# A gated cross-attention and mixture-of-experts block: projections as native fp32 products, the attention values copied by two engines, another order in the step

## The chip, the cores and the metric

One core of a Trainium2 chip runs the whole kernel. The metric is the device time of the program in microseconds (us), median over runs.

## What is computed

`x` is 128 x 64 x 128 (8192 tokens of 128 values), the context 128 x 64 x 96, all fp32. H = 16 heads of DH = 64, E = 14 experts, F = 256.

```python
xn = layer_norm(_layernorm(x), g_x, b_x);  cn = layer_norm(ctx_768, g_c, b_c)
q, k, v = heads(xn @ Wq), heads(cn @ Wk), heads(cn @ Wv)      # Wq 128x1024, Wk and Wv 96x1024
attn = softmax(einsum('bhid,bhjd->bhij', q, k) / 8)
out = merge(einsum('bhij,bhjd->bhid', attn, v))
x = x + tanh(g_xattn) * (out @ Wo)                            # Wo 1024x128
h = _layernorm(x)
e = argmax(h @ router_w);  w = softmax(h @ router_w)[e]
x = x + tanh(g_ffn) * w * (gelu(h @ w1[e] + b1[e]) @ w2[e] + b2[e])
```

## The kernel before

The attention part runs over 32 groups of 256 tokens (GT), each group two steps of one pair of sequences (128 tokens): `Plan(u, k)` counts them, g = 2u + k//2 is the group, s = 4u + k the step, k even or odd the half of a group. `run` unrolls u = 0, 1 and the last two and loops over the rest. The work is a pipeline written out by hand: in one group's two steps TensorE makes the projections of the next group (`job` 0 to 11), the scores of this one, the probabilities' transposes of the pair before, the value sums of two pairs before and the output projection of the group before; the routing of older groups runs beside it. Each engine has its own `step(p)` in which the order of its calls is the order of its queue; semaphores join them. Part two, the routed FFN over 80 tiles of 128 rows (`ffn_run`), starts when all groups are through.

A projection is a sum of three products. The weights are split at the start into a part rounded to the float32r type and the rest (`Wq_h`, `Wq_l` and so on: ScalarE's `high`, VectorE's `low`), the normalised inputs in each odd step into `XT_h`, `XT_l`, `CT_h`, `CT_l` by four POOL instructions (`split_in`, L463 to L467, from `xf` and `cf` that VectorE's `prep` wrote), and the attention's values into `OT_h` (ScalarE, `values_high`, L603, 128x1024) and `OT_l` (VectorE, `values_low`, L1074). TensorE's `split3` (L740 to L742) then adds h·h, h·l and l·h in PSUM. Jobs 0 to 3 make Q and 4, 7, 8, 9 make K, two products of 256 columns each; jobs 5, 6, 10, 11 make V, one product of 512 columns each. They alternate between two PSUM banks, so job n waits for ScalarE's copy of job n - 2 (`s_jobev`). `out_proj` (L845 to L849) is 24 matmuls of 256 columns into psM, the bank that the transposes and the router use in turn (`misc_free`).

The scores (L799) and the value sums (L821) are 32 native fp32 matmuls of 64 x 64 a step, the transposes (L836), the router (L881) and the FFN (L973, L983) native fp32 too. A softmax goes: scores, VectorE's maximum (L1046) and difference (L1053), ScalarE's exp (L616), VectorE's sums (L1061, L1066), POOL's normalising product (L450), TensorE's transposes, ScalarE's copies (L610), the value sums a step later.

In odd steps POOL's `send` writes the routed rows of an older group to their places in HBM with two indirect scatters (L486); it waits for VectorE's `weight` (L1134 to L1138). In even steps POOL's `roots` makes the reciprocal roots for the layer norms, from VectorE's `means_in` and `means_x2`. SP issues the input loads two groups ahead of the norms that use them.

Of the kernel before, what the change touches and what calls it, by code (L numbers as in the profile page):

```python
# [33 lines left out]
P = 128  # L34
# [12 lines left out]
def gated_block_kernel(nc, x, ctx768, g_xattn, g_ffn, g_x, b_x, g_c, b_c, Wq, Wk, Wv, Wo,  # L47
# [25 lines left out]
    with ExitStack() as stack:  # L73
# [10 lines left out]
        Wq_h, Wq_l = sb("Wq_h", [P, INNER], F32R), sb("Wq_l", [P, INNER], F32R)  # L84
        Wk_h, Wk_l = sb("Wk_h", [C, INNER], F32R), sb("Wk_l", [C, INNER], F32R)
        Wv_h, Wv_l = sb("Wv_h", [C, INNER], F32R), sb("Wv_l", [C, INNER], F32R)
        Wo_h, Wo_l = sb("Wo_h", [P, M8, D], F32R), sb("Wo_l", [P, M8, D], F32R)
# [21 lines left out]
        xf, cf = sb("xf", [P, GT]), sb("cf", [C, GT])  # L109
        XT_h, XT_l = sb("XT_h", [P, 2, GT], F32R), sb("XT_l", [P, 2, GT], F32R)  # L110
        CT_h, CT_l = sb("CT_h", [C, 2, GT], F32R), sb("CT_l", [C, 2, GT], F32R)
# [8 lines left out]
        OT_h, OT_l = sb("OT_h", [P, M8, GT], F32R), sb("OT_l", [P, M8, GT], F32R)  # L120
# [42 lines left out]
        HALF = M8 * GT  # L163
        raw_q, raw_k = QTf[:, HALF:HALF + INNER], QTf[0:C, HALF + INNER:HALF + 2 * INNER]
        raw_v, raw_o = Vf[0:C, HALF:HALF + INNER], Vf[:, HALF + INNER:HALF + 2 * INNER]
# [19 lines left out]
        s_raw = [sem(f"s_raw{i}") for i in range(4)]  # L185
# [3 lines left out]
        s_wh, s_wl = sem("s_wh"), sem("s_wl")  # L189
# [8 lines left out]
        s_hi, s_lo = sem("s_hi"), sem("s_lo")  # L198
# [5 lines left out]
        s_pv, s_oh, s_ol = sem("s_pv"), sem("s_oh"), sem("s_ol")  # L204
# [102 lines left out]
        def _(sp):  # L307
# [6 lines left out]
            for i, (w, raw) in enumerate(((Wq, raw_q), (Wk, raw_k), (Wv, raw_v))):  # L314
                sp.dma_start(raw, w).then_inc(s_raw[i], 16)
            sp.dma_start(raw_o.rearrange("p (m d) -> p m d", m=M8),
                         Wo.rearrange("(m p) d -> p m d", p=P)).then_inc(s_raw[3], 16)
# [59 lines left out]
        def _(pool):  # L377
# [75 lines left out]
            def split_in(p):  # L453

                g = p.group(-2)
                if g is None:
                    return
                par = p.par()

                pool.wait_ge(s_xf, 2 * (p.g + 3))  # L460
                if not (p.fixed and p.g < 0):
                    pool.wait_ge(s_job, 12 * (p.g + 1))
                pool.tensor_tensor(XT_h[:, par, :], xf[:, :], zero1[:, :].to_broadcast([P, GT]), ALU.add).then_inc(s_hi, 1)  # L463
                pool.tensor_tensor(CT_h[:, par, :], cf[:, :], zero1[0:C, :].to_broadcast([C, GT]), ALU.add).then_inc(s_hi, 1)
                pool.wait_ge(s_hi, 2 * (p.g + 3))
                pool.tensor_tensor(XT_l[:, par, :], xf[:, :], XT_h[:, par, :], ALU.subtract).then_inc(s_lo, 1)
                pool.tensor_tensor(CT_l[:, par, :], cf[:, :], CT_h[:, par, :], ALU.subtract).then_inc(s_lo, 1)  # L467

# [57 lines left out]
            split_in(Plan(-1, 2))  # L526
# [18 lines left out]
        def _(act):  # L545
# [7 lines left out]
            def weight_high(i, dst, raw):  # L553
                act.activation(dst, raw, ACT.Copy).then_inc(s_wh, 1)

# [40 lines left out]
            def values_high(p):  # L596

                s = p.pair(2)
                if s is None:
                    return  # L600
                act.wait_ge(s_pv, p.s - 1)
                dst = OT_h[:, :, (p.k % 2) * P:(p.k % 2 + 1) * P].rearrange("p m (b q) -> p b m q", b=2)
                act.activation(dst, psO[:, :].rearrange("p (b m q) -> p b m q", b=2, m=M8), ACT.Copy).then_inc(s_oh, 1)  # L603
# [27 lines left out]
            def route_exp(p):  # L631
                if p.group(3) is None:
# [4 lines left out]
            highs = ((Wq_h[:, :], raw_q), (Wk_h[:, :], raw_k), (Wv_h[:, :], raw_v),  # L637
                     (Wo_h[:, :, :].rearrange("p m d -> p (m d)"), raw_o))

            def high(i):  # L640
                act.wait_ge(s_raw[i], 16)
                weight_high(i, *highs[i])

            def step(p):
                if p.odd:
# [3 lines left out]
                    values_high(p)  # L649
                    probs_out(p, 0)  # L650
                    norm_T(p)
                    job(p, 10)
                    job(p, 11)
                    expo(p)
                    probs_out(p, 1)
                    attn_out(p)
                else:
                    norm_in(p)
                    values_high(p)
                    job(p, 0)  # L660
                    job(p, 1)
                    expo(p)
# [9 lines left out]
                    if p.fixed and p.s == 0:  # L672
                        high(3)
# [16 lines left out]
            high(0)  # L690
            act.wait_ge(s_xf, 1)
            act.activation(XT_h[:, 0, :], xf[:, :], ACT.Copy).then_inc(s_hi, 1)
            act.wait_ge(s_xf, 2)
            act.activation(CT_h[:, 0, :], cf[:, :], ACT.Copy).then_inc(s_hi, 1)
            high(1)
            high(2)
            for n in range(4):
# [635 lines left out]
```

## Time and profile before

| | |
|---|---|
| median of 3 runs | 895.0 us (894.57 to 899.9) |
| profiled execution | 900.65 us, its span 898.9 us |
| TensorE, matmuls | 776.1 us busy, 86% of the span |
| VectorE / ScalarE / POOL | 587.5 / 577.0 / 488.4 us busy |
| mean granted TensorE clock | 0.935 of full speed |

The attention part takes the span up to about 720 us, the FFN the rest. Busy shares are means over stages with different limits, so the attention part is read by itself. A native fp32 matmul leaves two pairs of records (weight load and matmul), a float32r matmul one pair; the dtype column says f32 for both. Records of float32r matmuls are told by their line.

### The profile page before, as it was taken

To read this page: it belongs to the slowest core of one execution; us is meant where nothing else is said; L and a number is where in the kernel's file an instruction comes from. 1 tells how busy PE (TensorE), PEld (TensorE's weight loads), DVE (VectorE), ACT (ScalarE), POOL (GpSimd) and SP (SyncE) were. 2 spreads that over 40 slices of the span, in tenths; PEclk is the share of its full clock that TensorE was granted. 3 is DMA by queue.
4 is the path that set the end of the run, shared out by engine and by line. 5 is a ranking of instruction groups with operands and counts; after the bars stand their busy time and mean duration, and the time that the engine had idled before them with its cause. 6 is when DMAs were issued, how large, how long until landed. Compare 5 with 4: busy or idle time off the path is not lost. (4 is left out here: it accounts for less than half of the span.)

```text
span 898.9 us, 34983 instructions
## 1 busy us (share of the span) xinstructions
PE 776.1 (86%) x12705; PEld 707.8 (79%) x12706; DVE 587.5 (65%) x1580; ACT 577.0 (64%) x1180; POOL 488.4 (54%) x1071
## 2 busy tenths in 40 slices
PE   6699999999999999999999999999996466677672
PEld 5488988988888888889988888888986355576562
DVE  4356777777777777777777777777775334445442
ACT  4567777777777777777777777777773133344341
POOL 2545566556656666655566556666555324544453
PEclk8989999999999999999999999999997578887886
DMA  4920011110000000101100000010000043333310
GB/s 113 279 59 19 18 37 36 38 34 28 28 28 28 28 28 28 40 29 37 34 28 28 28 28 28 28 33 27 21 26 14 24 122 108 105 96 95 95 53 0
DMA packets 50526, 43.90 MB, mean 49 GB/s; under 512 B 14633, under 2 KB 46027, under 8 KB 50475
## 3 DMA queue, kind: packets, MB, share of 16 engines
q1 hardware_dynamic: 43898, 30.53, 12.5%
q0 software_dynamic: 5632, 12.67, 4.0%
q8 instruction: 33, 0.54, 0.3%
q14 instruction: 19, 0.15, 0.1%
q10 hardware_dynamic: 944, 0.01, 0.1%
HBM read 28.55 MB, written 15.68 MB: 49 GB/s over the span
## 5 line engine op out<-in xcount | busy, mean ns | idle before, releaser
L450 POOL TENSOR_TENSOR probs<-probs,row_inv 128x1024 f32<-128x1024 f32 x64 | 122.0, 1907 | 53.5 <-DVE row_inv L1066 52.7
L570 ACT ACTIVATE KT<-psJ 128x512 f32<-128x512 f32 x128 | 76.2, 595 | 55.8 <-PE psJ L742 53.2
L799 PE MATMUL psS<-KT,QT 64*64 64x64 f32 x4096 | 90.9, 225 | 18.5 <-issue 12.8
L1061 DVE TENSOR_REDUCE row_sum<-probs 128x16 f32<-128x1024 f32 x64 | 77.8, 1215 | 40.2 <-ACT probs L616 40.2
L799 PEld LDWEIGHTS psS<-KT,QT 64*64 64x64 f32 x4096 | 75.6, 137 | 34.6 <-issue 30.5
L610 ACT ACTIVATE PTs<-psT 128x512 f32<-128x512 f32 x128 | 75.8, 592 | 37.5 <-PE psT L836 37.5
L1074 DVE TENSOR_TENSOR OT_l<-psO,OT_h 128x1024 fp32r<-128x1024 f32 x64 | 78.2, 1221 | 24.7 <-ACT OT_h L603 24.7
L570 ACT ACTIVATE V<-psJ 128x512 f32<-128x512 f32 x128 | 73.1, 598 | 25.3 <-PE psJ L742 21.8
L1046 DVE TENSOR_REDUCE row_max<-psS 128x16 f32<-128x1024 f32 x64 | 76.2, 1191 | 18.0 <-PE psS L799 18.0
L836 PE MATMUL psT<-ident,probs 128*128 128x128 f32 x512 | 79.9, 279 | 3.1 <-POOL probs L450 2.2
L616 ACT ACTIVATE probs<-probs 128x1024 f32<-128x1024 f32 x64 | 67.7, 1057 | 21.7 <-DVE probs L1053 21.1
L603 ACT ACTIVATE OT_h<-psO 128x1024 fp32r<-128x1024 f32 x64 | 65.6, 1025 | 24.5 <-PE psO L821 24.5
L740 PE MATMUL psJ<-XT_h,Wq_h 128*128 128x256 f32 x256 | 77.8, 304 | 3.1 <-ACT QT L570 3.1
L740 PE MATMUL psJ<-CT_h,Wk_h 96*128 96x256 f32 x256 | 77.9, 304 | 2.6 <-ACT QT L570 2.5
L1053 DVE TENSOR_TENSOR probs<-psS,row_max 128x1024 f32<-128x1024 f32 x64 | 78.0, 1219 | 1.1
L486 POOL DMA_INDIRECT rows_by_expert<-rows,place_i x64 | 64.6, 1009 | 25.5 <-issue 25.5
L570 ACT ACTIVATE QT<-psJ 128x512 f32<-128x512 f32 x128 | 75.3, 593 | 4.9 <-PE psJ L742 1.2
L821 PE MATMUL psO<-PTs,V 64*64 64x64 f32 x4096 | 75.2, 222 | 3.5 <-issue 2.0
L821 PEld LDWEIGHTS psO<-PTs,V 64*64 64x64 f32 x4096 | 67.5, 136 | 8.1 <-issue 4.0
L741 PE MATMUL psJ<-CT_l,Wk_h 96*128 96x256 f32 x256 | 72.7, 284 | 0.0
L742 PE MATMUL psJ<-CT_h,Wk_l 96*128 96x256 f32 x256 | 72.4, 283 | 0.0
L983 PE MATMUL psO<-w_sb,KT 128*128 x320 | 60.4, 321 | 13.5 <-ACT KT L718 7.8
(202 smaller groups left out, 2237.9 us busy)
## 6 DMA issues: line engine op xcount, KB each, us to landing
V<-rows_by_expert SPq DMA_DIRECT2D x40, 129.0 KB
QT<-rows_by_expert SPq DMA_DIRECT2D x40, 129.0 KB
x_in<-in_x_dram SPq DMA_DIRECT2D x32, 128.0 KB, 2.2
x_res<-in_x_dram SPq DMA_DIRECT2D x32, 128.0 KB, 2.1
c_in<-in_ctx_dram SPq DMA_DIRECT2D x32, 96.0 KB, 2.4
rows_by_expert<-pad_row SPq DMA_DIRECT2D x1, 1806.0 KB, 12.3
w_sb<-in_L_ffn_w_dram SPq DMA_DIRECT2D x1, 1792.0 KB, 8.9
rows_by_expert<-rows,place_i POOLq DMA_INDIRECT x64
```

Source lines behind the costliest of these rows:

```text
L450: pool.tensor_tensor(pr, pr, row_inv[:, p.k % 2, :].unsqueeze(2).to_broadcast([P, 16, SEQ]), ALU.mult).then_inc(s_norm, 1)
L570: act.activation(dst, psJ[n % 2][:, :], ACT.Copy).then_inc(s_jobev, 1)
L610: act.activation(PTs[:, (p.k - 1) % 2, half, :], psT[:, :], ACT.Copy).then_inc(s_ptev, 1)
L740: pe.matmul(outs, w_h, r_h, start=True, stop=False)
L741: pe.matmul(outs, w_h, r_l, start=False, stop=False)
L799: last = pe.matmul(psS[64 * c:64 * c + 64, col:col + SEQ], QT[part, p.par(), 2 * g + c, tok], KT[part, p.par(), 2 * g + c, tok], start=Tru ...
L821: last = pe.matmul(psO[64 * h:64 * h + 64, 512 * b + SEQ * m:512 * b + SEQ * m + SEQ], V[part, p.par(1), p.k % 2, head * DH:head * DH + DH ...
L836: last = pe.transpose(psT[:, P * g:P * g + P], src, ident[:, :])
L1046: dve.tensor_reduce(row_max[:, :], psS[:, :].rearrange("p (n k) -> p n k", k=SEQ), AX.X, ALU.max).then_inc(s_max, 1)
L1053: dve.tensor_tensor(probs[:, p.k % 2, :, :], psS[:, :].rearrange("p (n k) -> p n k", k=SEQ), row_max[:, :].unsqueeze(2).to_broadcast([P, 1 ...
L1061: dve.tensor_reduce(row_sum[:, :], pr, AX.X, ALU.add).then_inc(s_sum, 1)
L1074: dve.tensor_tensor(OT_l[:, :, cols].rearrange("p m (b q) -> p b m q", b=2), psO[:, :].rearrange("p (b m q) -> p b m q", b=2, m=M8), OT_h[ ...
```

## The change

All split tensors go. The weights are loaded straight into `Wq_sb`, `Wk_sb`, `Wv_sb`, `Wo_sb`; `prep` writes `XT` and `CT` itself; each projection is one native fp32 product a tile; the values are copied into `OT`, the first sequence's half by ScalarE and the second's by VectorE. The order of calls changes in the steps of TensorE, ScalarE and VectorE. The diff, cut to its core:

```diff
@@ gpsimd @@
-            def split_in(p):
...
             def step(p):
                 if p.odd:
-                    split_in(p)
                     send(p)
                     normalise(p)
...
@@ scalar @@
-            def values_high(p):
+            def values(p):
...
                 act.wait_ge(s_pv, p.s - 1)
-                act.activation(dst, psO[:, :].rearrange("p (b m q) -> p b m q", b=2, m=M8), ACT.Copy).then_inc(s_oh, 1)
+                act.activation(OT[:, :, at:at + SEQ], psO[:, 0:512].rearrange("p (m q) -> p m q", m=M8),
+                               ACT.Copy).then_inc(s_ot, 1)
...
             def step(p):
                 if p.odd:
                     job(p, 8)
                     norm_x2(p)
                     job(p, 9)
-                    values_high(p)
+                    values(p)
+                    norm_T(p)
+                    expo(p)
                     probs_out(p, 0)
-                    norm_T(p)
                     job(p, 10)
+                    probs_out(p, 1)
                     job(p, 11)
-                    expo(p)
-                    probs_out(p, 1)
                     attn_out(p)
                 else:
-                    norm_in(p)
-                    values_high(p)
                     job(p, 0)
                     job(p, 1)
-                    expo(p)
+                    norm_in(p)
+                    values(p)
                     job(p, 2)
                     job(p, 3)
                     probs_out(p, 0)
                     job(p, 4)
                     job(p, 5)
+                    expo(p)
                     route_exp(p)
+                    probs_out(p, 1)
                     job(p, 6)
-                    probs_out(p, 1)
                     job(p, 7)
...
@@ tensor @@
             def job(p, n):
-                    pe.wait_ge(s_lo, 2 * (p.g + 2))
+                    pe.wait_ge(s_xf, 2 * (p.g + 2))
...
-                        last = split3(bank[:, GT * i:GT * i + GT], w_h[:, cols], w_l[:, cols], r_h[:, par, :], r_l[:, par, :])
+                        last = pe.matmul(bank[:, GT * i:GT * i + GT], w[:, (m0 + i) * P:(m0 + i + 1) * P], src[:, par, :],
+                                         start=True, stop=True)
...
-                    last = split3(bank[:, :], CT_h[:, par, tok], CT_l[:, par, tok], Wv_h[:, cols], Wv_l[:, cols])
+                    last = pe.matmul(bank[:, :], CT[:, par, pr * P:pr * P + P], Wv_sb[:, 512 * h:512 * h + 512],
+                                     start=True, stop=True)
...
             def out_proj(p):
-                pe.wait_ge(s_oh, 2 * p.g)
+                pe.wait_ge(s_ot, 2 * p.g)
+                pe.wait_ge(s_otv, 2 * p.g)
                 for m in range(M8):
-                    pe.matmul(psM[:, 0:GT], Wo_h[:, m, :], OT_h[:, m, :], start=(m == 0), stop=False)
-                    pe.matmul(psM[:, 0:GT], Wo_l[:, m, :], OT_h[:, m, :], start=False, stop=False)
-                pe.wait_ge(s_ol, 2 * p.g)
-                for m in range(M8):
-                    last = pe.matmul(psM[:, 0:GT], Wo_h[:, m, :], OT_l[:, m, :], start=False, stop=(m == M8 - 1))
+                    last = pe.matmul(psM[:, 0:GT], Wo_sb[:, m, :], OT[:, m, :], start=(m == 0), stop=(m == M8 - 1))
...
             def step(p):
                 if p.odd:
                     if p.fixed and p.s == 1:
-                        pe.wait_ge(s_wl, 4)
+                        pe.wait_ge(s_wo, 16)
                     scores(p)
                     prep(p)
                     job(p, 8)
+                    value_sums(p)
                     job(p, 9)
-                    value_sums(p)
+                    post_b(p)
+                    job(p, 10)
+                    job(p, 11)
                     probs_T(p, 0)
-                    job(p, 10)
-                    post_b(p)
-                    job(p, 11)
                     out_proj(p)
                     probs_T(p, 1)
                 else:
...
-                    value_sums(p)
                     job(p, 0)
                     job(p, 1)
+                    value_sums(p)
                     post_a(p)
-                    probs_T(p, 0)
                     job(p, 2)
                     job(p, 3)
+                    probs_T(p, 0)
                     router(p)
                     job(p, 4)
                     job(p, 5)
                     probs_T(p, 1)
+                    job(p, 6)
                     rank(p)
-                    job(p, 6)
                     job(p, 7)
...
@@ vector @@
             def prep(p):
-                    dve.wait_ge(s_lo, 2 * (p.g + 2))
-                dve.tensor_scalar(xf[:, :], psM[:, 0:GT], gx_col[:, :], bx_col[:, :], ALU.mult, ALU.add).then_inc(s_xf, 1)
+                    dve.wait_ge(s_job, 12 * (p.g + 1))
+                dve.tensor_scalar(XT[:, p.par(), :], psM[:, 0:GT], gx_col[:, :], bx_col[:, :], ALU.mult, ALU.add).then_inc(s_xf, 1)
...
-            def values_low(p):
+            def values(p):
+                dve.wait_ge(s_pv, p.s - 1)
+                dve.tensor_copy(OT[:, :, at:at + SEQ], psO[:, 512:1024].rearrange("p (m q) -> p m q", m=M8)).then_inc(s_otv, 1)
...
             def step(p):
                 if p.odd:
                     scores_max(p)
+                    prep(p)
+                    values(p)
+                    scores_sub(p)
                     weight(p)
-                    prep(p)
-                    values_low(p)
-                    scores_sub(p)
                     sums(p)
                 else:
                     stats_in(p)
+                    scores_max(p)
                     means_in(p)
-                    scores_max(p)
                     scores_sub(p)
                     residual(p)
                     means_x2(p)
                     route(p)
+                    values(p)
                     places(p)
-                    values_low(p)
                     sums(p)
...
-            low(0)
...
-            low(1)
-            low(2)
             stats_in(Plan(-1, 2))
+            means_in(Plan(-1, 2))
             prep(Plan(-1, 2))
-            means_in(Plan(-1, 2))
```

## Rows read from the trace of the kernel before

**Rows 1.** The page: busy us (share of the span) by engine; busy tenths in 40 slices

```profile
PE 776.1 (86%) x12705; PEld 707.8 (79%) x12706; DVE 587.5 (65%) x1580; ACT 577.0 (64%) x1180; POOL 488.4 (54%) x1071
PE   6699999999999999999999999999996466677672
PEclk8989999999999999999999999999997578887886
```

**Rows 2.** Stretches: us, busy us (x) of PE, PEld, DVE, ACT, POOL, clock, DMA

```profile
93.06:112.39 19.33, 19.33 (x375) 17.95 (x374) 15.40 (x39) 15.40 (x29) 11.35 (x27) 1.00 0.08 21
400.39:441.52 41.13, 40.02 (x747) 36.63 (x747) 31.39 (x77) 31.35 (x58) 24.68 (x56) 1.00 0.10 30
```

**Rows 3.** Timeline (start us, us), scores and scatters; L486's spread; psS's idle (us, times)

```profile
421.18 0.97 POOL L486 DMA_INDIRECT rows_by_expert<-rows,place_i  x1 [0.30 <-issue]
421.02 1.16 PE L799 MATMUL psS<-KT,QT 64*64 64x64 f32 x42
422.64 0.61 PE L799 MATMUL psS<-KT,QT 64*64 64x64 f32 x21 [0.47 <-issue]
...
93.06 1.16 PE L799 MATMUL psS<-KT,QT 64*64 64x64 f32 x64
L486 POOL DMA_INDIRECT rows_by_expert<-rows,place_i x64: 972/990/1207, 111.4 to 719.1; - x64
...
663.73 0.98 POOL L486 DMA_INDIRECT rows_by_expert<-rows,place_i  x1 [0.31 <-issue]
666.85 1.16 PE L799 MATMUL psS<-KT,QT 64*64 64x64 f32 x64
...
  issue: 12.8, 27
```

**Rows 4.** Timeline: first and last of 11 evenly spaced records; two with 512 columns

```profile
412.94 0.28 PE L741 MATMUL psJ<-CT_l,Wk_h 96*128 96x256 f32 x1
...
414.12 0.28 PE L742 MATMUL psJ<-CT_h,Wk_l 96*128 96x256 f32 x1
...
416.15 0.39 PE L741 MATMUL psJ<-Wv_l,CT_h 96*128 96x512 f32 x1
416.38 0.39 PE L742 MATMUL psJ<-Wv_h,CT_l 96*128 96x512 f32 x1
```

**Rows 5.** Groups by line (busy, mean ns); L983's min/median/max ns; timeline of FFN and router

```profile
L741 PE MATMUL psJ<-CT_l,Wk_h 96*128 96x256 f32 x184 | 51.9, 282 | 0.0
L741 PE MATMUL psJ<-Wv_l,CT_h 96*128 96x512 f32 x92 | 36.2, 394 | 0.0
...
L799 PE MATMUL psS<-KT,QT 64*64 64x64 f32 x4096 | 90.9, 225 | 18.5 <-issue 12.8
...
L983 PE MATMUL psO<-w_sb,KT x320: 274/275/578, 730.6 to 886.5; 128*128 x160
...
765.40 0.61 PE L983 MATMUL psO<-w_sb,KT 128*128 x4
765.29 0.53 PEld L983 LDWEIGHTS psO<-w_sb,KT 128*128 128x128 f32 x4
407.11 0.53 PEld L881 LDWEIGHTS psM<-rw_sb,n2T 128*128 128x128 f32 x4
```

**Rows 6.** Groups by line on ScalarE and VectorE, 133 to 606 us; POOL's timeline

```profile
L603 ACT ACTIVATE OT_h<-psO 128x1024 fp32r<-128x1024 f32 x46 | 47.2, 1026 | 17.6 <-PE psO L821 17.6
L1074 DVE TENSOR_TENSOR OT_l<-psO,OT_h 128x1024 fp32r<-128x1024 f32 x46 | 56.2, 1222 | 14.3 <-ACT OT_h L603 14.3
...
418.82 0.19 POOL L479 TENSOR_TENSOR rows<-token,zero 128x2 int32<-128x2 int32 x1
```

**Rows 7.** Timeline of the start with its two longest stops; the stretch 40 to 50

```profile
35.66 0.39 PE L740 MATMUL psJ<-XT_h,Wq_h 128*128 128x256 f32 x1 [3.07 <-ACT QT L570]
44.78 1.98 PE L799 MATMUL psS<-KT,QT 64*64 64x64 f32 x64 [2.98 <-DVE Wo_l L1162]
...
40.00:50.00 10.00, 7.02 (x90) 6.36 (x89) 4.40 (x5) 3.41 (x6) 2.42 (x3) 0.71 0.92 244
```

More of the change, by code:

```diff
@@ L184, in gated_block_kernel @@
         s_small, s_ffn, s_bias = sem("s_small"), sem("s_ffn"), sem("s_bias")
-        s_raw = [sem(f"s_raw{i}") for i in range(4)]
+        s_wq, s_wk, s_wv, s_wo = sem("s_wq"), sem("s_wk"), sem("s_wv"), sem("s_wo")
         s_in = [sem("s_in0"), sem("s_in1")]
@@ L313, in _ @@
             load_in(1, 1, 0)
[L314 to L317, printed above, removed]
+            sp.dma_start(Wq_sb[:, :], Wq).then_inc(s_wq, 16)
+            sp.dma_start(Wk_sb[:, :], Wk).then_inc(s_wk, 16)
+            sp.dma_start(Wv_sb[:, :], Wv).then_inc(s_wv, 16)
+            sp.dma_start(Wo_sb[:, :, :], Wo.rearrange("(m p) d -> p m d", p=P)).then_inc(s_wo, 16)
             for g in (2, 3):
@@ L451, in normalise @@
                                    ALU.mult).then_inc(s_norm, 1)
-            def split_in(p):
[L455 to L467, printed above, removed]
             def send(p):
@@ L736, in misc_free @@
                     pe.wait_ge(*misc[0])
-            def split3(outs, w_h, w_l, r_h, r_l):
-                pe.matmul(outs, w_h, r_h, start=True, stop=False)
-                pe.matmul(outs, w_h, r_l, start=False, stop=False)
-                return pe.matmul(outs, w_l, r_h, start=False, stop=True)
             def prep(p):
@@ L811, in value_sums @@
                 if not (p.fixed and p.s < 3):
-                    pe.wait_ge(s_ol, p.s - 2)
+                    pe.wait_ge(s_ot, p.s - 2)
+                    pe.wait_ge(s_otv, p.s - 2)
                 pe.sem_inc(s_pvgo, 1)
@@ L945, in _ @@
             for n in range(10):
-                if n in (0, 4, 5):
-                    pe.wait_ge(s_wl, (0, 4, 5).index(n) + 1)
+                if n == 0:
+                    pe.wait_ge(s_wq, 16)
+                if n == 4:
+                    pe.wait_ge(s_wk, 16)
+                if n == 5:
+                    pe.wait_ge(s_wv, 16)
                 if n == 7:
@@ L1034, in prep @@
                 dve.wait_ge(s_prep, p.g + 3)
[L1035 to L1039 removed]
+                if not (p.fixed and p.g < 0):
+                    dve.wait_ge(s_job, 12 * (p.g + 1))
+                dve.tensor_scalar(XT[:, p.par(), :], psM[:, 0:GT], gx_col[:, :], bx_col[:, :], ALU.mult, ALU.add).then_inc(s_xf, 1)
+                dve.tensor_scalar(CT[:, p.par(), :], psM[0:C, GT:2 * GT], gc_col[:, :], bc_col[:, :], ALU.mult,
                                   ALU.add).then_inc(s_xf, 1)
@@ L1066, in sums @@
                 dve.reciprocal(row_inv[:, p.k % 2, :], row_sum[:, :]).then_inc(s_inv, 1)
-            def values_low(p):
+            def values(p):
                 if p.pair(2) is None:
                     return
-                cols = slice((p.k % 2) * P, (p.k % 2 + 1) * P)
-                dve.wait_ge(s_oh, p.s - 1)
-                dve.tensor_tensor(OT_l[:, :, cols].rearrange("p m (b q) -> p b m q", b=2),
-                                  psO[:, :].rearrange("p (b m q) -> p b m q", b=2, m=M8),
-                                  OT_h[:, :, cols].rearrange("p m (b q) -> p b m q", b=2),
-                                  ALU.subtract).then_inc(s_ol, 1)
+                at = (p.k % 2) * P + SEQ
+                dve.wait_ge(s_pv, p.s - 1)
+                dve.tensor_copy(OT[:, :, at:at + SEQ], psO[:, 512:1024].rearrange("p (m q) -> p m q", m=M8)).then_inc(s_otv, 1)
             def residual(p):
@@ L1179, in step @@
                     route(p)
+                    values(p)
                     places(p)
-                    values_low(p)
                     sums(p)
-                    if p.fixed and p.s == 0:
-                        low(3)
             dve.wait_ge(s_const, 20)
```

57 lines of the change are left out of this document (8 added, 49 removed).

## The prediction

> **What bounds the kernel now.** I read the page's busy lines first: TensorE is busy 86% of the span, 9 tenths in almost every slice from the 3rd to the 30th, the granted clock at 9 there; the other engines stay at 54 to 65% [rows 1]. Then the busy times by stretch. One group (two steps, 256 tokens) is cut from one even step's scores to the next: 19.33 us early on, and 41.13 us for two, 20.57 each, in the loop, at a clock of 1.00 (the 2.4 GHz level). In the loop TensorE is busy for all but 0.6 us a group, VectorE and ScalarE for 15.7, POOL for 12.3 [rows 2]. The timeline of TensorE then shows no wait between the blocks of a group: what TensorE executes is the period, and 32 groups of it are some 650 of the 900 us. The FFN behind it, from about 720 on, isn't touched.
>
> One thing in a group isn't work. The scores of a step are 64 records in one run of 1.16 us, as at 93.06 and 666.85; at 421.02 they break off after 42 and go on at 422.64, with "issue" as the releaser, that is, without any wait that the profile shows. The view of this tile counts 27 such stops [rows 3], all in even steps. What goes with a stop is POOL's pair of scatters (L486): the second one starts at 421.18 and the stop ends 1.5 us later. At 93.06 no scatter has run yet (the first is at 111.4); before 666.85 the second was at 663.73, under the output projection, and TensorE ran through [rows 3]. I take the stop to belong to scatters that fall on a dense burst of small matmuls. Its price is the difference of the periods, 20.57 - 19.33 = 1.24 us a group.
>
> **The projections.** An fp32r product is one record (weight load plus matmul). With 256 columns the starts lie (414.12 - 412.94)/10 = 0.118 us apart, with 512 columns 0.23 us [rows 4]. A group has 8 Q/K jobs of 6 records, 4 V jobs of 3 records with 512 columns, and 24 records of the output projection: 48 x 0.118 + 12 x 0.23 + 24 x 0.118 = 11.25 us.
>
> Native fp32 isn't in the trace at these widths, but it is at others. A native matmul leaves two records (the FFN's second layer: 80 tiles x 2 calls, 320 records; the scores: 64 steps x 32 calls, 4096 records) [rows 5]. What a record costs with 256 columns must be bounded. From below: as one fp32r pass, 0.118. From above: the FFN's native records with 128 columns start (0.61 - 0.275)/3 = 0.112 us apart, nearly as far as an fp32r record with 256. If that is the streaming, a column costs twice, and 256 columns cost 0.224 (2 x 0.112) to 0.236 (2 x 0.118), 512 columns 0.45 to 0.47. But the spacing could also be the weight load's, so I look at the durations: fp32r takes 282 ns with 256 and 394 ns with 512 columns, 0.44 ns a column over a constant 170 ns; native fp32 takes 275 ns with 128 and 225 ns with 64, which on that line are 240 and 126 columns, about twice the real ones [rows 5]. The ends of matmuls are modelled in a profile, so this isn't proof; but spacing and durations can both be read as two passes a record, four a product. I take 0.23 and 0.46.
>
> A product of 256 columns then costs 2 x 0.23 = 0.46 us where three fp32r records cost 0.354. The Trainium skill says the same of the number (FP8 and Floating Point Precision, TensorE Precision Notes): true FP32 takes four passes through the array. By that rule four passes stand where three stood, 4/3 of 11.25 or 15.0 us a group, which speaks against this change; the trace agrees as far as the durations go, and has no wide native product.
>
> After: 32 records of Q/K and 16 of the output projection at 0.23, 8 of V at 0.46: 11.04 + 3.68 = 14.72 us, **+3.47 us a group** (bounds +3.1 and +3.85), x 32 = **+111 us** (99 to 123). Nothing hides it: TensorE sets the period.
>
> **What the other engines lose.** POOL's four split instructions go. The copy of psO, 1.03 us on ScalarE and then 1.22 us on VectorE, becomes half the columns on each, side by side: some 0.6 us each [rows 6]. Twice a group that takes 0.9 us off ScalarE and 1.2 off VectorE. All of it lies beside TensorE and is worth nothing by itself.
>
> **The new order.** I laid the steps out with these durations, from an even scores' start: scores to 1.1, jobs 0 and 1 to 2.95, value sums to 4.05, then jobs 2 to 7 with the transposes, odd scores 11.2 to 12.3, prep, job 8 to 13.7, value sums to 14.8, jobs 9 to 11 to 17.8, transposes, output projection 18.25 to 21.95, transposes, next at 22.7. The waits with the least cover: job 4 needs ScalarE's copy of job 2 (6.6 against 6.95); job 11 that of job 9 (16.5 against 16.9); the output projection the copy n2T (17.5 against 18.25). ScalarE's copy of job 11 now stands behind probs_out of half 1, which waits for the transposes after the output projection: done at 23.8, with attn_out queued behind it, and TensorE's next job 1 asks for it at 24.7. TensorE's added wait on VectorE's half of the values asks at 18.25 for what is done at 15.65. The input loads on SP's queue wait for ScalarE's norm_in, which moves behind jobs 0 and 1, 2 to 3 us later; they are due a group later. So no new wait; but were ScalarE 1 us late there, it would cost 1 us x 32.
>
> The move that pays is VectorE's: weight() goes from ahead of prep to behind scores_sub. POOL's send waits for it, and no longer stands behind split_in. Weight would end at about 17.8. From send's first instruction (418.82) to its second scatter (421.18) are 2.36 us [rows 3, 6]: that scatter would start at 20.2, and the time in which a stop could come be over by 21.7, all under transposes and output projection, as in the case of 663.73. So I expect the stop to go: 27 x 1.24 = **-33.5 us** (bounds -33.5 and 0).
>
> **Start and end.** TensorE's two long stops at the start are 3.07 us behind ScalarE, which waits for POOL's first shift (split_in and roots in front of it; means_in, and so roots, now comes before prep), and 2.98 us for the split of Wo. The clock then averages 0.71 over 40 to 50 us: 5.8 us at the 1.2 GHz level, of which half, 2.9 us, is lost [rows 7]. All three should go: **-9** (bounds -4 and -12). The last two output projections run where the clock has fallen, in the slices behind the 30th [rows 1]: 24 x 2 x 0.118 = 5.7 us become 16 x 2 x 0.23 = 7.4, +1.7 each: **+3**.
>
> **Sum.** +111 - 33.5 - 9 + 3 = +71.5 us on the profiled execution's 900.65 (span 898.9): 972. The median of the runs shown is 895.0, 5.65 below it, so 966.5; I say **966**, 7.9% slower. The likeliest case's own range, from the bounds of the records (-12, +12) and of the start: 952 to 981.
>
> **Rivals.**
> 1. The stop stays, or the scatters hit another burst (both value sums now stand behind a job), or ScalarE's copy of job 11 comes 2 us late and costs the next job 1 us: 966 + 33.5 = 1000. For it: that scatters cause the stop is only a coincidence in time. Against: the two even scores without it [rows 3]. Chance 0.20.
> 2. The other side: a native record takes one pass, and the 0.112 us are the weight load's. A product then costs 2 x 0.118 instead of 0.354, a group's 11.25 us become 7.5, TensorE's work 15.6 against ScalarE's 14.8: -120 - 33.5 - 9 on 900.65, less 5.65, is 732; with waits that TensorE no longer covers I say 745. It decides where a record with 256 columns costs under 0.195 us (19.33 - 11.25 + 64 x 0.195 = 20.57). For it: the router's native matmuls stream 14 columns, and their four weight loads span 0.53 us, as the FFN's with 128 columns do; so the load alone could set that spacing. Against: the durations [rows 5]. The Trainium skill (TensorE: Matmul & The Clock Gate, LDWEIGHTS) has a load go by its columns at 1.2 a ns, 107 ns for 128; by that rule 0.112 would need no second pass, and no run here separates the two. Chance 0.07.
> 3. Mixed: the gains larger and the records cheaper, 905 to 950, or all of it worse, above 1005. Chance 0.07.
>
> The forecast has 0.66. To hold 8 in 10 the range takes the forecast and most of rival 1: 950 to 1005. Within 1%, about what a measurement of this kernel can tell from no change, lies between the cases and can only be a part of the third: 0.02. Faster is rival 2, 0.07; slower 0.91.
>
> **What would show it.** Right: the jobs' matmuls as two records a product, 0.22 to 0.24 us apart (V 0.45 to 0.47); a group period of 22.5 to 23.1; even scores in one run of 1.16 us; L486's scatters under the output projection; no split instruction on POOL. A period near 24 with "issue" ahead of a burst is rival 1, records 0.12 apart are rival 2. Stops of TensorE with ScalarE's copies as releaser would mean that my order's cover was wrong.

## The result and the profile after

The changed kernel takes 936.98 us (median, 929.06 to 942.02) where the kernel before takes 897.42 (894.57 to 900.2): a ratio of 1.044, with an interval of 1.040 to 1.047. The prediction had the direction; its 966 is 29 us too high, and the time lies below its range. The profiled execution took 934.25 us.

The page of after, busy us by engine; that of before is in [rows 1].

```profile
PE 835.5 (90%) x11809; PEld 669.6 (72%) x11810; DVE 534.9 (57%) x1574; ACT 539.8 (58%) x1174; POOL 409.7 (44%) x947
```

TensorE alone became busier, by 59 us, with 900 records fewer. The stretches of after (us, then busy us and count of PE, PEld, DVE, ACT and POOL, then clock, share of the DMA engines and GB/s) are cut as in [rows 2]; the first is one group, the second two:

```profile
89.94:112.09 22.15, 22.15 (x346) 17.38 (x345) 14.19 (x38) 14.64 (x29) 9.10 (x24) 1.00 0.10 30
400.13:444.44 44.31, 44.31 (x691) 34.76 (x690) 28.30 (x76) 29.27 (x58) 19.62 (x49) 1.00 0.09 28
```

A group takes 22.16 us in the loop (20.57 before; 22.5 to 23.1 were named as the sign of the forecast), all of it TensorE's work; early and late groups are now alike. Groups by line, shapes apart (busy us, mean ns), and the timeline of the same stretch (start us, us) show the records:

```profile
L725 PE MATMUL psJ<-Wv_sb,CT 96*128 96x512 f32 x256 | 126.0, 594 | 0.8 <-ACT KT L540 0.8
L795 PE MATMUL psM<-OT,Wo_sb 128*128 128x256 f32 x512 | 117.5, 383 | 0.5 <-ACT n2T L599 0.5
```

```profile
400.13 1.16 PE L747 MATMUL psS<-KT,QT 64*64 64x64 f32 x64
...
411.32 1.16 PE L747 MATMUL psS<-KT,QT 64*64 64x64 f32 x64
...
416.14 1.88 PE L725 MATMUL psJ<-Wv_sb,CT 96*128 96x512 f32 x4
...
418.30 3.62 PE L795 MATMUL psM<-OT,Wo_sb 128*128 128x256 f32 x16
418.56 1.05 POOL L461 DMA_INDIRECT rows_by_expert<-rows,place_i  x1 [0.48 <-issue]
419.91 0.97 POOL L461 DMA_INDIRECT rows_by_expert<-rows,place_i  x1 [0.30 <-issue]
```

A block lasts its spacings and one last record, so 256 columns are (3.62 - 0.383) / 15 = 0.216 us apart, and 512 columns (1.88 - 0.594) / 3 = 0.429. Both scores run through, and the scatters lie under the output projection, where the prediction had laid them (18.4 and 19.8 us into the group).

The milestones on TensorE, first of before, then of after (scores of the third and of the 63rd pair, the transpose of `t_cols` at the end of the attention part; the 63rd pair of before is in [rows 3]):

```profile
52.96 1.16 PE L799 MATMUL psS<-KT,QT 64*64 64x64 f32 x64
719.16 0.58 PE L995 MATMUL psM<-ident,t_cols 128*1 128x128 f32 x2 [3.49 <-DVE t_cols L1269]
```

```profile
47.24 1.16 PE L747 MATMUL psS<-KT,QT 64*64 64x64 f32 x64
709.93 1.16 PE L747 MATMUL psS<-KT,QT 64*64 64x64 f32 x64
758.58 0.58 PE L944 MATMUL psM<-ident,t_cols 128*1 128x128 f32 x2 [3.49 <-DVE t_cols L1199]
```

| stretch | before | after | difference | predicted |
|---|---|---|---|---|
| to the third pair | 52.96 | 47.24 | -5.7 | -9 + 5 = -4 |
| loop, 30 groups | 613.89 | 662.69 | +48.8 | 30 x 3.47 - 33.5 = +70.6 |
| drain | 52.31 | 48.65 | -3.7 | +3 + 1.7 = +4.7 |
| FFN, to the end of the span | 179.7 | 173.9 | -5.8 | 0 |

(The drain is what lies between the last loop milestone and the end of the attention part. The 5 in the first line is the dearer first 24 jobs, the 1.7 in the drain the last two output projections; both are part of the prediction's 111.) The FFN isn't touched, and two profiled executions of the same kernel differ there by as much: 173.9 and 178.2 us in after and after_again, 178.7 and 173.2 in send_first and send_first_again. Start, loop and drain give +39.4, the difference of the medians 39.6. So the loop holds most of the error.

### The profile page after: what moved, and what is told of

It reads as the page before. It is cut to its first block and busy times, and to the rows that moved or that the text cites. A ratio compares the mean times of both kernels' runs of the same rounds, so it can differ in the third digit from the quotient of the medians.

```text
span 932.5 us, 33075 instructions
## 1 busy us (share of the span) xinstructions
PE 835.5 (90%) x11809; PEld 669.6 (72%) x11810; DVE 534.9 (57%) x1574; ACT 539.8 (58%) x1174; POOL 409.7 (44%) x947
## 5 line engine op out<-in xcount | busy, mean ns | idle before, releaser
L721 PE MATMUL psJ<-CT,Wk_sb 96*128 96x256 f32 x512 | 139.2, 395 | 0.8 <-ACT QT L540 0.8
L725 PE MATMUL psJ<-Wv_sb,CT 96*128 96x512 f32 x256 | 126.0, 594 | 0.8 <-ACT KT L540 0.8
L721 PE MATMUL psJ<-XT,Wq_sb 128*128 128x256 f32 x512 | 124.2, 386 | 0.0
L795 PE MATMUL psM<-OT,Wo_sb 128*128 128x256 f32 x512 | 117.5, 383 | 0.5 <-ACT n2T L599 0.5
L795 PEld LDWEIGHTS psM<-OT,Wo_sb 128*128 128x128 f32 x512 | 95.9, 192 | 12.7 <-ACT n2T L599 0.7
L721 PEld LDWEIGHTS psJ<-XT,Wq_sb 128*128 128x128 f32 x512 | 92.0, 190 | 13.4 <-issue 0.7
L721 PEld LDWEIGHTS psJ<-CT,Wk_sb 96*128 96x128 f32 x512 | 87.3, 190 | 12.1 <-ACT QT L540 1.2
L785 PEld LDWEIGHTS psT<-ident,probs 128*128 128x128 f32 x512 | 63.9, 141 | 39.9 <-issue 32.1
L747 PEld LDWEIGHTS psS<-KT,QT 64*64 64x64 f32 x4096 | 66.4, 136 | 16.6 <-issue 16.6
L747 PE MATMUL psS<-KT,QT 64*64 64x64 f32 x4096 | 75.2, 223 | 0.8 <-ACT KT L540 0.8
```

The source lines that it names most:

```text
L721: last = pe.matmul(bank[:, GT * i:GT * i + GT], w[:, (m0 + i) * P:(m0 + i + 1) * P], src[:, par, :], start=True, stop=True)
L725: last = pe.matmul(bank[:, :], CT[:, par, pr * P:pr * P + P], Wv_sb[:, 512 * h:512 * h + 512], start=True, stop=True)
L747: last = pe.matmul(psS[64 * c:64 * c + 64, col:col + SEQ], QT[part, p.par(), 2 * g + c, tok], KT[part, p.par(), 2 * g + c, tok], start=Tru ...
L785: last = pe.transpose(psT[:, P * g:P * g + P], src, ident[:, :])
L795: last = pe.matmul(psM[:, 0:GT], Wo_sb[:, m, :], OT[:, m, :], start=(m == 0), stop=(m == M8 - 1))
```

## The experiments

Theory: a native record costs two passes, less than I took, and a stop comes where a pair of scatters falls on a burst of 64x64 matmuls (scores, value sums). Rivals: the stop has another cause; the new order or the two half copies are worth something by themselves. They ran on three chips, each with the kernel before beside them: it took 895.37 us on the first chip (send_first, late_weight, native_old_order, bench), 889.96 on the second (native_old_shift, send_first_out_native, one_copy, send_first_start) and 897.93 on the third (send_first_out_late, send_first_again, start_old, after_again). So ratios to it are compared across chips and times within one.

### Before, with the scatters sent first

```diff
 # POOL, odd step of the kernel before
-                    split_in(p)
                     send(p)
+                    split_in(p)
```

> The kernel before, with POOL's send ahead of split_in in the odd step; all else is unchanged. Theory (a pair of scatters that falls on a dense burst of small matmuls stops TensorE): the second scatter starts near 417.4 instead of 421.2 in a group that begins its next scores at 421.0, so under jobs and output projection; the stop in the even scores goes, the period falls from 20.57 to about 19.33, and 27 x 1.24 = 33 us are gained: 897 becomes about 864. Rival (the stop belongs to the scores behind the output projection, or to the place in the code, not to POOL): even scores still break off after some 42 records, 897.

871.65 us, a ratio of 0.971 (0.966 to 0.976). The scatters now lie under a V job and the output projection, and the scores stay whole:

```profile
420.66 1.05 POOL L486 DMA_INDIRECT rows_by_expert<-rows,place_i  x1 [0.48 <-issue]
422.01 0.97 POOL L486 DMA_INDIRECT rows_by_expert<-rows,place_i  x1 [0.30 <-issue]
425.47 1.16 PE L799 MATMUL psS<-KT,QT 64*64 64x64 f32 x64
...
640.08 1.16 PE L799 MATMUL psS<-KT,QT 64*64 64x64 f32 x64
```

From the third to the 63rd pair (52.12 to 640.08) it takes 587.96 us, 25.9 less than before; no scores of this run break off. So the stop was worth 26 us and not 33.5: the prediction's 1.24 a group compared the loop with an early group. The loop's groups without a stop average 19.6 us and not 19.33; waits for ScalarE's Q copies are a part of that, 14 waits of together 3.4 us in the repetition below, send_first_again, whose loop takes 587.93 us. This kernel, one line from the kernel before, beats both.

### After, with the scatters later

```diff
 # VectorE, odd step of the kernel after
-                    weight(p)
                     sums(p)
+                    weight(p)
```

> The changed kernel with VectorE's weight() behind sums() in the odd step, so that POOL's scatters come about 3 us later: the second near 422.9 where the even scores begin at 422.3. Theory (scatters on a burst): even scores break off again with issue as the releaser, up to 1.24 us a group, 955 to 970 in all. Rival (the stop has nothing to do with the scatters): 937, no stop.

980.49 us, a ratio of 1.094 (1.090 to 1.098). Timeline of TensorE and POOL:

```profile
420.16 1.00 PE L747 MATMUL psS<-KT,QT 64*64 64x64 f32 x45
421.58 0.35 PE L747 MATMUL psS<-KT,QT 64*64 64x64 f32 x5 [0.41 <-issue]
422.34 0.48 PE L747 MATMUL psS<-KT,QT 64*64 64x64 f32 x14 [0.41 <-issue]
```

```profile
419.55 1.03 POOL L461 DMA_INDIRECT rows_by_expert<-rows,place_i  x1 [0.51 <-issue]
420.89 0.97 POOL L461 DMA_INDIRECT rows_by_expert<-rows,place_i  x1 [0.30 <-issue]
```

The scatters again overlap the even scores, and the scores break off twice with nothing to wait for: 2.66 us from first start to last end where they took 1.16. That is 1.5 x 30 = 45 us, and the ratio is 0.050 above after's, also some 45 us. The stop came back as the theory had it, but dearer than its 955 to 970. The cause is the place of the scatters; no arithmetic was touched.

### After, with the old order of the steps

TensorE, ScalarE and VectorE keep the order of before; the arithmetic, the loads and POOL are after's.

```diff
 # VectorE, odd step; its even step, TensorE and ScalarE have the order of the kernel before
                     scores_max(p)
+                    weight(p)
                     prep(p)
                     values(p)
                     scores_sub(p)
-                    weight(p)
                     sums(p)
```

> The changed kernel with the order of calls of the kernel before in the steps of TensorE, ScalarE and VectorE; native products, the two half copies and the start stay. Theory (the order is worth something only through where the scatters fall, and without split_in POOL sends early in any case): no stop, a period of 22.1 to 22.3, about 937 as the changed kernel. Rival 1 (the new order is what took the stop away): the stop is back, 22.16 + 1.24 = 23.4 us a group, about 970. Rival 2 (the old order has waits of its own that the new one took away): a period over 22.4 with ScalarE or POOL as releaser.

990.88 us, a ratio of 1.107 (1.103 to 1.111), dearer than the theory and rival 1 had it. The scores are whole, and yet two groups take 47.70 us, with TensorE idle for 2.73. The sign is that of rival 2, ScalarE as the releaser; but the wait isn't the old order's own, as the next experiment shows. Timeline, and the stretch:

```profile
415.90 1.16 PE L770 MATMUL psO<-PTs,V 64*64 64x64 f32 x64
416.71 1.03 POOL L461 DMA_INDIRECT rows_by_expert<-rows,place_i  x1 [0.51 <-issue]
418.05 0.97 POOL L461 DMA_INDIRECT rows_by_expert<-rows,place_i  x1 [0.30 <-issue]
419.63 0.60 ACT L572 ACTIVATE OT<-psO 128x512 f32<-128x512 f32 x1 [2.64 <-remote]
419.63 0.69 DVE L1023 COPY OT<-psO 128x512 f32<-128x512 f32 x1 [3.17 <-remote]
...
421.23 3.69 PE L795 MATMUL psM<-OT,Wo_sb 128*128 128x256 f32 x16 [1.64 <-ACT n2T L599]
...
439.68 1.61 PE L770 MATMUL psO<-PTs,V 64*64 64x64 f32 x64
...
400.00:447.70 47.70, 44.97 (x693) 35.33 (x692) 29.05 (x77) 29.44 (x58) 19.50 (x48) 1.00 0.09 26
```

The first scatter begins 0.35 us before the value sums end at 417.06. Both copies wait for the value sums alone; both start together at 419.63, 2.6 us after they ended by the profile and 0.6 us after the second scatter. `n2T` stands behind them on ScalarE, and the output projection waits for it, 35.7 us in 30 groups. This is a second form of the same trouble: the burst is through by the profile, but its readers start late; what holds them isn't shown. In the next group the pair of scatters begins 0.70 us into the value sums (at 440.38) and both forms meet: the value sums take 1.61 us, and the copies start at 443.41, 0.7 us after the second scatter.

### The same, with `weight` one place later

```diff
 # VectorE, odd step of the kernel above
-                    weight(p)
                     prep(p)
+                    weight(p)
```

> native_old_order with one line moved: VectorE's weight() behind prep() in the odd step, 1.07 us later. Nothing is taken away from any engine. Theory (a scatter that begins inside a burst of 64x64 matmuls withholds what TensorE signals until half a microsecond after the second scatter; in native_old_order the pair at 416.71 and 418.05 began inside the value sums of 415.90 to 417.06, whose copies started only at 419.63): the scatters fall behind the burst, the copies start at once, the output projection no longer waits 1.64 and 0.92 us for n2T, and the time falls from 991 to 937 to 950 us. Rival (the old order of the step costs the time itself, as the value sums come a job later and the copies with them): 985 to 995 us.

936.58 us, a ratio of 1.054 (1.050 to 1.059), where the kernel above had 1.107.

```profile
414.33 1.16 PE L770 MATMUL psO<-PTs,V 64*64 64x64 f32 x64
...
415.56 0.60 ACT L572 ACTIVATE OT<-psO 128x512 f32<-128x512 f32 x1
...
415.92 1.05 POOL L461 DMA_INDIRECT rows_by_expert<-rows,place_i  x1 [0.48 <-issue]
...
400.00:443.80 43.80, 43.80 (x691) 34.99 (x690) 28.74 (x76) 30.01 (x58) 19.45 (x49) 1.00 0.09 29
```

Counted from the even scores, the scatters come 0.8 us later. The first begins 0.43 us behind the burst, the copy 0.07 behind it, and nothing waits. One line of VectorE was worth 1.95 us a group. The old order, with the scatters out of the bursts, is 0.25 us a group faster in this stretch than after's new order; from the third to the 63rd pair it takes 659.6 us against 662.7.

### The output projection alone as native fp32

send_first with `Wo_sb` and `OT` in place of the four split tensors; `values_low` is gone from VectorE.

```diff
-                    pe.matmul(psM[:, 0:GT], Wo_h[:, m, :], OT_h[:, m, :], start=(m == 0), stop=False)
-                    pe.matmul(psM[:, 0:GT], Wo_l[:, m, :], OT_h[:, m, :], start=False, stop=False)
...
-                    last = pe.matmul(psM[:, 0:GT], Wo_h[:, m, :], OT_l[:, m, :], start=False, stop=(m == M8 - 1))
+                    last = pe.matmul(psM[:, 0:GT], Wo_sb[:, m, :], OT[:, m, :], start=(m == 0), stop=(m == M8 - 1))
```

> send_first with only the output projection as native fp32 (16 records of 256 columns in place of 24), the high and low parts of Wo and of the attention values gone with VectorE's subtractions; all other projections as replicated products. By the spacing that the kernel after shows, 0.216 us: 16 x 0.216 - 24 x 0.118 = 0.62 us a group, 20 us in 32 groups: 891 to 892. By the prediction's 0.23: 0.85 a group, 27 us: 899. If the subtractions on VectorE or the copies' waits cost time in send_first (15 waits of 0.5 us for ScalarE's job copies), the time comes out up to 8 us lower: 884.

935.74 us, a ratio of 1.053 (1.047 to 1.058) where send_first has 0.971: some 70 us dearer, and none of the three forecasts. Timeline, a stretch, and TensorE's waits for `n2T` in the whole run (us, times, longest):

```profile
407.81 1.16 PE L818 MATMUL psO<-PTs,V 64*64 64x64 f32 x64
...
408.81 1.05 POOL L486 DMA_INDIRECT rows_by_expert<-rows,place_i  x1 [0.48 <-issue]
...
411.57 1.02 ACT L603 ACTIVATE OT<-psO 128x1024 f32<-128x1024 f32 x1 [2.52 <-remote]
...
413.49 6.73 PE L842 MATMUL psM<-OT,Wo_sb 128*128 128x256 f32 x16 [2.33 <-ACT n2T L629]
...
637.49 5.40 PE L842 MATMUL psM<-OT,Wo_sb 128*128 128x256 f32 x16 [1.66 <-ACT n2T L629]
...
413.50:420.00 6.50, 6.50 (x16) 5.21 (x17) 2.66 (x10) 1.77 (x3) 2.22 (x2) 0.53 0.00 0
...
PE psM L842 <- ACT n2T L629: 42.5, 29, 2.3
```

With the subtraction gone, VectorE's `weight` and so the scatters come earlier, and the first begins 0.16 us before the value sums end. The copy comes 2.6 us late, TensorE idles 2.3 us, and in this group the granted clock is then 0.53 for the whole projection: 6.73 us where it mostly takes 3.72. The output projection waits so in 29 groups, 42.5 us in all, and six of these projections are slow (5.2 to 6.7 us), 11 us more than at 3.72: together 53.6 us. The slow ones don't follow from the length of the wait alone: of eight waits of 2.3 us five are followed by one and three are not, and the sixth follows a wait of 1.66. That all this hangs on the place of the scatters needed a test, and a reference on one chip:

```diff
 # VectorE, odd step
-                    weight(p)
                     prep(p)
+                    weight(p)
```

> send_first_out_native with one line moved: VectorE's weight() behind prep() in the odd step, 1.07 us later, so that the pair of scatters, which began there at 408.81 inside the value sums of 407.81 to 408.97, begins behind them. Theory (that run's 64 us were 20 for the native output projection and the rest the 2.3 us wait for n2T and the half clock that followed it, both after a scatter that began inside a burst): the wait goes, and the kernel is slower than send_first in the same call by 16 x 0.216 - 24 x 0.118 = 0.62 us a group, 20 us. By the prediction's 0.23 us a record: 27 us slower than send_first. Rival (the native output projection or the missing subtractions are slow by themselves): 55 to 65 us slower than send_first, as in send_first_out_native.

> send_first once more, word for word, as the reference of send_first_out_late on the same chip. Theory (the stops are all that this change removes): 0.97 of the kernel before of this call. Rival (its gain hung on the chip of the first call): 0.98 or more.

881.67 us against 870.26 for send_first_again on the same chip (0.984 and 0.969 of before): 11.4 dearer, not 55 to 65. The two profiled spans with the native output projection, 932.5 and 878.5 us, are 54.0 apart, close to those 53.6. Stretches of two groups, the native output projection first, then send_first_again:

```profile
400.00:440.08 40.08, 40.08 (x732) 36.25 (x731) 26.14 (x73) 30.59 (x59) 24.58 (x57) 1.00 0.10 31
```

```profile
400.00:439.15 39.15, 38.99 (x750) 36.00 (x750) 31.00 (x77) 30.80 (x59) 24.61 (x57) 1.00 0.10 32
```

0.47 us a group, 14 in 30 groups, where the theory had 0.62. The spacings asked for 0.62, or 18.7; the 3.4 us of waits for ScalarE's Q copies that send_first has in the loop aren't there in the other, which leaves 15. The prediction's 0.23 would have given 25.4 less those waits. The third pair starts at 48.45 and not at 52.68, 4.2 us earlier, as no split of Wo waits there, and so the total is below 14.

### The costs by themselves

A kernel of TensorE streams alone, each of one width; then 22 rounds of 8 native matmuls and one burst of 64 records, with a POOL scatter every 7.5 us from the fifth round on. It computes nothing of the reference.

> Not the block at all: TensorE alone streams matmuls of one kind after another (native fp32 with 64 to 512 columns, fp32r with 128 to 512), nothing else runs beside it; then rounds of 16 native records with 256 columns and a burst of 64 small ones, without scatters in the first 4 rounds, and with single scatters by POOL at drifting distances in the next 18. Only 1 MB of zeros at most is written to the output. Theory for the records: native spacing is two passes once these take longer than the weight load: 0.108 to 0.113 at 64 and 128, 0.163 at 192, 0.216 at 256, 0.323 at 384, 0.429 at 512. For fp32r, if its extra 11 ns at 256 and 19 ns at 512 belong to the mode: 0.118, 0.175 (384) and 0.232 also here; if they come from the other engines of the kernel: 0.109, 0.163 and 0.216. Theory for the scatters: only bursts that begin within about 1.5 us behind a scatter's start break off, by 0.3 to 0.7 us. Rival: none does, or all do.

Groups by shape (w is fp32, wr float32r; busy us of the stream, mean ns of a record):

```profile
L73 PE MATMUL ps<-w 128*128 128x512 f32 x32 | 13.9, 592 | 0.0
...
L73 PE MATMUL ps<-wr 128*128 128x512 f32 x24 | 5.6, 391 | 0.0
...
L73 PE MATMUL ps<-w 128*128 128x128 f32 x32 | 3.8, 277 | 0.0
L73 PE MATMUL ps<-w 128*128 128x64 f32 x32 | 3.7, 273 | 0.0
...
L73 PE MATMUL ps<-wr 128*128 128x256 f32 x24 | 3.0, 283 | 0.0
```

By the same working as above (busy less one record, over the spacings): native 512 columns 0.429 us, 128 columns 0.114, 64 columns 0.111; float32r 512 columns 0.226 and 256 columns 0.118. With 64 columns a native record comes no sooner than with 128: at these widths the spacing stands on a floor of some 0.11 us, and the streaming can't be read from it. And a float32r record carries about 0.012 us over its columns even where no other engine works, a native one 0.003 (at 2.4 GHz 512 columns are 0.213 us a pass).

Bursts and scatters, two cases of the same view:

```profile
140.94 0.92 PE L81 MATMUL psS<-w 64*64 64x64 f32 x46
142.09 0.56 PE L81 MATMUL psS<-w 64*64 64x64 f32 x18 [0.24 <-issue]
...
150.97 1.16 PE L81 MATMUL psS<-w 64*64 64x64 f32 x64
```

```profile
140.82 0.99 POOL L55 DMA_INDIRECT rows_by_expert<-sent,place  x1 [0.28 <-POOL idle L59]
...
149.52 0.99 POOL L55 DMA_INDIRECT rows_by_expert<-sent,place  x1 [0.28 <-POOL idle L59]
```

Of 22 bursts, three overlap a scatter by 0.6 us or more, and these three take 1.45, 1.71 and 1.83 us. All others take 1.16, two of them with an overlap of some 0.24 us at an end. The forecast that a burst breaks off when it begins within 1.5 us behind a scatter's start missed: the bursts of 112.19, 150.97 and 165.20 begin 1.0, 1.45 and 0.8 us behind one and stay whole. What counts is the overlap. The wide native matmuls next to the bursts were never held up.

### The copies and the start

```diff
 # one_copy: the kernel after, values copied whole by ScalarE
-                act.activation(OT[:, :, at:at + SEQ], psO[:, 0:512].rearrange("p (m q) -> p m q", m=M8),
-                               ACT.Copy).then_inc(s_ot, 1)
+                dst = OT[:, :, at:at + P].rearrange("p m (b q) -> p b m q", b=2)
+                act.activation(dst, psO[:, :].rearrange("p (b m q) -> p b m q", b=2, m=M8), ACT.Copy).then_inc(s_ot, 1)
```

> The kernel after with the attention values copied whole by ScalarE (128x1024, about 1.05 us) and not half by VectorE. Theory (the halves are worth nothing, as the output projection begins at 418.30 and its last input on ScalarE ends 0.8 us before): 935 to 939 us, that of the kernel after. Rival (the longer copy delays n2T or the second transposes' copy onto the output projection): 0.5 us a group, 952 us.

934.88 us, a ratio of 1.051 (1.047 to 1.056) where before took 889.96. After itself wasn't measured on that chip, so the ratio doesn't settle it; the stretch of two groups is after's (44.30 and 44.31 us), so the halves are worth nothing in the loop:

```profile
397.40:441.70 44.30, 44.30 (x692) 34.75 (x691) 25.62 (x72) 30.50 (x59) 19.48 (x48) 1.00 0.09 28
```

```diff
 # start_old: the kernel after, one line of VectorE at the start put back
-            means_in(Plan(-1, 2))
             prep(Plan(-1, 2))
+            means_in(Plan(-1, 2))
```

> The kernel after with one line at the start put back: VectorE's means of the second group behind its projections' inputs (prep) and not ahead. Theory (that line is one of the two stops at the start, 3.07 us before ScalarE's QT): the first value sums and the scores of the third pair come 3 us later, 50 in place of 47.2, and 3 us stay to the end. Rival (native jobs are longer and cover it): the scores of the third pair at 47 to 48, no difference.

> The kernel after once more, word for word, as the reference of start_old on the same chip. By the first measurement 1.044 of the kernel before of this call; one_copy's 1.051 on another chip would be no cost of the single copy if this one gives 1.05 there too.

938.37 us, and after_again 937.73 (1.0435 of before, 1.039 to 1.048). The scores of the third pair start at 47.75 and 47.60: the rival's case, the line does nothing here. The spans, 936.7 and 937.3, are over 4 us longer than the 932.5 above, though the 63rd pair of after_again starts at 710.29 (709.93 above): that is the FFN from run to run.

The whole order of the start, on send_first (the means ahead of `prep`, POOL's roots ahead of `split_in`, the split of Wo behind that of Wv):

```diff
 # VectorE's part alone
             stats_in(Plan(-1, 2))
-            prep(Plan(-1, 2))
             means_in(Plan(-1, 2))
+            prep(Plan(-1, 2))
```

> The kernel before with two edits: the scatters ahead of the splitting additions on GpSimd, as in send_first, and the start put in the order of the kernel after (the means of the second group ahead of its projections, GpSimd's roots ahead of its splits, the high and low parts of Wo right behind those of Wv). Theory (the start is worth 9 us by itself, independent of the arithmetic): about 862 us, 9 below send_first's 871.7, with the stops of 3.07 and 2.98 us gone from the first 50 us. Rival (the start's stops only move, for instance to the first wait for Wv): 869 to 872.

863.67 us, 0.972 of before (0.968 to 0.976), where send_first has 0.971 and, again, 0.969: nothing gained, though the time is near the theory's 862; before is 5 us faster on that chip, and the ratio decides. The third pair starts at 45.46, 6.7 us earlier than in send_first, but the fourth at 63.08, only 0.4 earlier. Between them:

```profile
51.50 0.49 DVE L1014 BATCH_NORM_STATS2 bn<-x_in 128x6 f32<-128x128 f32 x2 [3.29 <-DMA c_in<-in_ctx_dram]
...
56.81 0.58 PE L739 MATMUL psJ<-CT_h,Wk_h 96*128 96x256 f32 x1 [4.48 <-ACT QT L570]
```

VectorE reaches an input load 3.3 us before it lands, and everything in order behind it is late. After waits for the same load (3.03 us), but its longer jobs cover it. A stop taken out of the start was put back one step later by a transfer, as the rival had it.

## Why the prediction was wrong, by its own steps

**The price of a native record failed, and it explains the loop.** That a product leaves two records of two passes each was right; 0.23 and 0.46 should have been 0.216 and 0.429. A group's projections cost 48 x 0.216 + 8 x 0.429 = 13.80 us, +2.55 over the 11.25 and not +3.47; in 32 groups +82 us and not +111. The balance closes: 19.60 us a group without a stop (send_first) and 2.55 are 22.15, and after shows 22.16. The step that failed is the bound "from above" (0.224 to 0.236), which was used as the range of the value. It doubled two spacings that each hold something else: 0.118 holds a float32r record's own 0.011 us over its 256 columns, which doesn't double, and the FFN's 0.112 stands on the floor that the streams of 64 and 128 columns share (0.111 and 0.114), most likely the weight load. Rival 2 doubted that row rightly and then drew one pass from it. Given two passes, columns and clock needed no such row: 2 x 256 / 2.4 GHz = 0.213; after's own spacings bear it out, (0.429 - 0.216) / 256 = 0.83 ns a column, two cycles of 2.4 GHz.

**That the price alone makes up the miss is luck.** 111 - 82 = 29 us are as many as 966 lies above the time, but other terms missed too and cancel. Between the two profiled executions the sum is 37.7 us too high (71.3 by the table, 33.6 measured): the loop gives 21.8 of it (27.6 by the price, less 5.8 by the stop), the drain 8.4, the FFN 5.8, the start 1.7. The other way, by 8.4 us, go the 5.65 that the prediction took off and the 2.7 by which after's profiled execution lies below its median.

The Trainium skill (FP8 and Floating Point Precision, TensorE Precision Notes) has true FP32 take four passes. The trace agrees: two records of 0.216 us are 0.432, four passes of 256 columns at 2.4 GHz 0.427. The prediction applied this rule as 4/3 of the float32r time, 15.0 us a group; the ratio of passes holds, but the float32r time is not three passes alone, and 13.80 were measured.

**The stop** went as laid out, with the scatters where the prediction put them. Its size was 26 us, not 33.5; the loop's balance says the same (48.8 - 30 x 2.55 = -27.7). That the scatters cause it was a coincidence in time when I wrote it; send_first, late_weight and bench show it.

**The start** came to -5.7 where -4 followed; with the measured price of the first 24 jobs (+3.8) it would have been -5.2, so the -9 was near. One part is shown: without the split of Wo the third pair comes 4.2 us earlier (send_first_out_late). The rest isn't: the one line tried alone does nothing, and the whole order on the float32r kernel loses its gain to a load.

**The copies** were worth nothing, as said. **The new order** made no new wait (in the loop after shows none on TensorE), but in the loop it isn't what pays either: the old order with the scatters clear of the bursts is as fast. **The end** was -3.7 and not +4.7; some half of the +3 was in the 111 already, and the rest took the clock of before for granted. The first of the last two output projections runs at the full clock (3.62 us at 722.28) and the drain's mean clock is 0.81 where it was 0.68. It goes with the new order and not with the arithmetic: native_old_shift, native products in the old order, takes 52.2 us there at a clock of 0.76. Why the clock held is open.

**The rivals.** Rival 1's case, a scatter on another burst, didn't come in after, but it is real: native_old_order is it, by 0.35 us. Rival 2's one pass is refuted by the 0.216. The time fell into rival 3, "the records cheaper", which had 0.07: the range's lower end came from a bound that was taken for granted.

## What to carry to other kernels

Price a matmul of a kind that the trace lacks by its passes, columns and clock, and then add what neighbouring rows show of constant cost; don't multiply a spacing that holds a constant or another engine part's limit. Where an engine's stall has no releaser, look for what runs on POOL at that moment, and ask how near the next burst is: here a line of VectorE moved by one place, which shifted the scatters by 0.8 us, was worth 2 us a group, three quarters of what the change of arithmetic cost.

## What the runs showed of the hardware

A burst of 64x64 matmuls and a POOL scatter disturb each other in two forms: a burst that overlaps one breaks off or stretches (0.3 to 0.7 us more for a single scatter in bench, 1.07 at the stop of [rows 3], 1.5 for a pair in late_weight), and when a pair's first scatter begins inside a burst, 0.16 and 0.35 us before its end in the cases shown, the copies behind it start only 0.4 to 0.6 us after the second scatter, 2.6 us after the burst. The matmuls of 256 and 512 columns under the same scatters run on. What inside the chip joins the two isn't shown. Waits of 1.7 to 2.3 us ahead of the output projection were followed in six groups of send_first_out_native by a granted clock of 0.53 to 0.70 over the projection, of which 0.53 is near the 1.2 GHz level; three waits of 2.3 us in the same run, and one of 1.64 us in native_old_order (3.69 us for the same projection), were not.
